# A vision tower block on one core: first rows loaded ahead of the weights over two queues, a third row pair in a room of its own, recurrence tables made in the second iteration

## The chip, the cores and the metric

The kernel runs on one core of a Trainium2 chip. Time is device microseconds of one execution; the kernel before has a median of 889.7 us over three runs (889.7, 889.79 and 886.8). One execution was taken apart by the hardware profiler: its own time is 887.4 us and its span 885.5 us.

## The reference

`x` is (8, 64, 56, 56), float32. Three blocks follow one another, the last two with a residual:

```python
t  = unfold3x3(x)                                # (8, 3136, 64*9): the nine neighbours of each pixel
h1 = relu(t @ W1 + b1)                           # 64 channels
h  = (t * sigmoid(h1 @ W2 + b2)) @ W3 + b3       # gates on the 576 unfolded channels, then the mix

xn = layernorm(h)                                # linear recurrence, 128 complex states
A  = exp(-exp(nu_log) + 1j * exp(theta_log))
u  = xn @ ((B_re + 1j*B_im) * exp(gamma_log)[:, None]).T
s  = recurrence(s[l] = A * s[l-1] + u[l])        # along the 3136 positions of an image
h  = h + real(s @ (C_re + 1j*C_im).T) + xn @ D.T

xn = layernorm(h)                                # eight experts, all of them used
w  = softmax(mean(xn, over the 8 images) @ Wr + br)
for e in range(8):
    z = relu(batchnorm1(xn @ W1[e] + b1[e]))
    z = relu(batchnorm2(z @ W2[e] + b2[e]))
    y += w[:, e] * (z @ Wo[e] + bo[e])
out = h + y
```

## The kernel before, in words

The 56 image rows are taken as 28 pairs; one pair of all eight images is 448 columns and 128 partitions (two rows of 64 channels). Work on the pairs is a pipeline over 33 iterations `it`: in iteration `it` the convolution of pair `it` is made, the gates and the mix of pair `it-1`, the first layernorm and the recurrence of pair `it-2`, the recurrence's output and the second layernorm of pair `it-3`, the experts of pair `it-4` and the output of pair `it-5`. The first 6 and the last 7 iterations are written out, those between run in a hardware loop of two iterations per turn.

Each engine has a program of its own, and semaphores join them. Nothing plans the order: within an iteration every engine works through the list that stands in its `body`, written by hand (SP at L430, POOL from L493, ACT from L616, DVE from L959, PE from L1223). An instruction that waits holds up all that stands behind it on its engine, and a DMA that an engine issues is an instruction in that list.

**Rows of x.** A pair has three tiles: `xa` (its two rows), `xb` (the rows outside of them) and `xc` (rows shifted by a column), with two rooms each. `load_x(s, q)` (L361 to L376) issues eight DMAs on SP, two for `xa`, two for `xb` and four for `xc`; from the third pair on it first waits until convolution `s-2` is done and all nine gatings of pair `s-2` are through. The convolution multiplies in halves of a float: DVE casts `xa` to `xa_hi` (`split_rows`, L1014; for the first pair L839), ACT casts `xb` to `xb_hi` (`split_outer`, L609), and POOL subtracts to make `xa_lo` and `xb_lo` (`split_x`, L485, the operations at L489 and L491).

**The start.** SP issues the logs of the recurrence, its matrices (`ssm`), the convolution weights (eight DMAs), the first pair of rows, the mix weights, the second pair and the expert weights, in that order. ACT's queue takes `consts`, the gate weights `w2raw` and `b2raw` (read twice, for both halves of the partitions) and the biases `b1col` and `b3col` (L560 to L564). ACT then makes the sine (`trig`, L566), puts the gate weights together (L575 to L584) and casts them and the convolution weights (`w_gate_hi` L586, `w_conv_hi` L588). POOL makes the low parts `w_gate_lo` (L463) and `w_conv_lo` (L467). DVE makes the decay and its powers by doubling (L781, called from the loop at L811 to L833), the chunk weights `g_in`, `ct` and `w_st` (L842 to L862), and casts the first rows at L839, behind the doublings.

**Extra work of the early iterations.** `drive` (L78) runs work ahead of an iteration's list: the lag weights (iteration 1), batch norm columns (2) and expert factors (3) on DVE and PE, and the recurrence's weights on PE (iteration 1, L1163; the transposes of `c_raw` at L1159 before all iterations need `ssm`). In DVE's list `between_weights` (L1032) stands for the chunk input weights in iteration 1 and the batch norm factors in iteration 2; PE's `expert_factors` (L1189) waits for the latter.

**Names of the steps.** On DVE: `gating(k)` multiplies gate k with a tile of x (L967), `centre`, `channel_sums`, `variance` and `normalise` make the layernorms (L921 to L955; the power between them is POOL's `rstd`, L500 and L506), `second_residual` makes `h` after the recurrence (L1030), `expert(e)` applies the router weight (L1061), `chunk_rotation`, `chunk_scan` and `state_rotation` make the recurrence (L1072, L1079, L1087), `router_sums` L1095 and `finish` L1104. On POOL: `biased_residual` (`h2c`, L513), `conv_out_low` (`h_lo`, L540), `chunk_sums` (`u`, L527) and `output_states` (`xst`, L534). On PE: `gate_product(k)` and `mix_product(k)` by the helper `mm` at L1153, `first_turn` and `second_turn` (transposes at L1261), `first_turn_back` and `second_turn_back` (L1269, from `xnt` back), `output_turn` (L1288), `weights_turn` (L1320), `weights_spread` (the matmul on `wmask` that spreads the router's weights), and `l1_pair`, `l2_pair` and `l3` for the experts. ACT's `spread_copies` makes `wbs` (L647) and `csts` (L649).

In iteration order, PE's list has `weights_turn`, `l1_pair(0)`, `l1_pair(2)`, `second_turn`, `weights_spread`, `l2_pair(0)`, `l1_pair(4)`, `first_turn_back`, `mix_product(8)`, `l2_pair(2)`, `l1_pair(6)`, `chunk_inputs`, `second_turn_back` (see the diff).

## Time and profile before

| what | value |
|---|---|
| median of three runs | 889.7 us |
| the profiled execution: its time, its span | 887.4 us, 885.5 us |
| busy share: PE, DVE, ACT, POOL | 93%, 85%, 55%, 48% |
| mean granted TensorE clock, share of full speed | 0.991 |
| moved by DMA | 34.22 MB, mean 39 GB/s |

Busy time is the part of the span in which an engine has an instruction under way. PE is TensorE, DVE VectorE, ACT ScalarE, POOL GpSimd, and SP the engine that issues most DMAs. Times are microseconds from the start of the span. In a row of the timeline the first number is the start, the second the length, and the bracket is the idle time of that engine before the instruction with what ended it; `x4` are four instructions taken together, which start at the time that stands in front. A matmul's row begins when its engine takes it up.

### The profile page before, as it was taken

What the parts mean: (1) busy time and instruction counts of PE and PEld (TensorE: products, weight loads), DVE (VectorE), ACT (ScalarE), POOL (GpSimd) and SP (SyncE); (2) the same over time, 40 slices, a digit from 0 to 9 for tenths busy, and PEclk for the clock granted to TensorE, in tenths of its full rate; (3) what the DMA queues carried; (4) which work ended last, traced back from release to release, by engine and by line L of the source; (5) the groups of instructions that cost most, each with busy time, mean ns of one, the idle gap of its engine ahead of it and who ended that gap; (6) DMA issues with size and microseconds to landing.
All of it is one profiled execution on the core that took longest, in us unless ns stands there. A gap on an engine that the chain in (4) does not pass through costs nothing.

```text
span 885.5 us, 20164 instructions
## 1 busy us (share of the span) xinstructions
PE 826.1 (93%) x6369; PEld 519.3 (59%) x6369; DVE 755.2 (85%) x1559; ACT 483.6 (55%) x921; POOL 425.4 (48%) x342
## 2 busy tenths in 40 slices
PE   0588799999999999999999999999999999999986
PEld 0455556665666566665666566656666566656542
DVE  5868798988899888988898889988898889888863
ACT  3354366555656565656655565656565665556332
POOL 2544545644555454644554455545464455443310
PEclk9999899999999999999999999999999999999999
DMA  4322222012211221022202221122102220200000
GB/s 91 77 42 43 41 43 53 12 43 53 51 22 29 51 51 36 15 51 51 51 6 45 51 51 23 29 51 51 36 15 51 51 51 10 51 5 11 13 11 21
DMA packets 131177, 34.22 MB, mean 39 GB/s; under 512 B 124318, under 2 KB 131014, under 8 KB 131142
## 3 DMA queue, kind: packets, MB, share of 16 engines
q1 hardware_dynamic: 130478, 33.32, 17.7%
q10 hardware_dynamic: 664, 0.45, 0.2%
q8 instruction: 19, 0.31, 0.1%
q14 instruction: 16, 0.13, 0.0%
HBM read 27.33 MB, written 6.42 MB: 38 GB/s over the span
## 4 chain that ended last, share of the span: by engine, by line
PE 84%; DVE 6%; issue 4%; POOL 3%; DMA 1%; ACT 1%; SPq 1%; DVEq 0%; POOLq 0%; ACTq 0%
PE bank L1153 76%; PE bank L1261 3%; PE bank L1269 3%; PE bank L1288 1%; POOL rstd L500 1%; DMA logs<-in_L_attn_gamma_log_dram 1%; PE bank L1320 1%; POOL rstd L506 1%; DMA xc<-in_x_dram 0%; DVE powers L781 0%; DVE h1s L1050 0%; DVE z L1061 0%; DVE gated L967 0%; POOL xb_lo L491 0%; DVE z L889 0%
## 5 line engine op out<-in xcount | busy, mean ns | idle before, releaser
L624 ACT ACTIVATE gate<-bank,b2col 128x448 f32<-128x448 f32 x252 | 149.8, 634 | 154.5 <-PE bank L1153 132.2
L686 ACT ACTIVATE z<-bank,c1col 128x448 f32<-128x448 f32 x224 | 126.6, 632 | 130.6 <-PE bank L1153 128.3
L1153 PE MATMUL bank<-z,w_l 64*64 64x448 f32 (+1 forms) x1344 | 192.1, 552 | 2.7 <-ACT z L686 1.6
L1061 DVE SCALAR_TENSOR_TENSOR z<-bank,nc2col,wbs 128x448 f32<-128x448 f32 x224 | 142.4, 679 | 10.0 <-PE bank L1153 5.6
L967 DVE SCALAR_TENSOR_TENSOR gated<-gate,xa 128x448 f32<-128x448 f32 x168 | 119.4, 753 | 0.1
L500 POOL TENSOR_TENSOR rstd<-varr,halfpow 112x8 f32<-112x8 f32 x28 | 82.8, 2957 | 65.2 <-DVE varr L942 65.2
L1153 PEld LDWEIGHTS bank<-z,w_l 64*64 64x64 f32 (+1 forms) x1344 | 58.2, 133 | 87.6 <-issue 64.1
L513 POOL TENSOR_TENSOR h2c<-h,csts 128x448 f32<-128x448 f32 x28 | 31.9, 1141 | 150.6 <-ACT csts L649 150.6
L1153 PE MATMUL bank<-xn,w_l 64*64 64x448 f32 x896 | 100.9, 543 | 0.1
L1153 PE MATMUL bank<-h1s,w_gate_hi 128*128 128x448 f32 x224 | 90.6, 404 | 2.7 <-ACT gate L624 2.6
L489 POOL TENSOR_TENSOR xa_lo<-xa,xa_hi 128x464 fp32r<-128x464 f32 x28 | 53.6, 1916 | 80.0 <-DVE xa_hi L1014 75.5
L1153 PE MATMUL bank<-gated,w_mixA 128*64 128x448 f32 x448 | 89.6, 540 | 0.0
L1153 PE MATMUL bank<-h1s,w_gate_lo 128*128 128x448 f32 x224 | 82.7, 369 | 0.0
L926 DVE TENSOR_REDUCE hsum<-bank 112x8 f32<-112x512 f32 x56 | 38.4, 686 | 32.7 <-PE bank L1261 32.5
L1153 PEld LDWEIGHTS bank<-gated,w_mixA 128*64 128x64 f32 x448 | 32.4, 137 | 52.2 <-issue 39.5
L1050 DVE TENSOR_TENSOR h1s<-h,h1s 64x448 fp32r<-64x448 f32 x56 | 55.5, 991 | 6.9 <-ACT h L665 5.2
L1153 PEld LDWEIGHTS bank<-xn,w_l 64*64 64x64 f32 x896 | 32.3, 132 | 40.3 <-issue 33.9
L520 POOL TENSOR_TENSOR gated_lo<-gated,gated_hi 128x448 fp32r<-128x448 f32 x28 | 40.5, 1448 | 30.5 <-ACT gated_hi L656 30.5
L527 POOL TENSOR_TENSOR u<-m_cos,m_sin 128x224 f32<-128x224 f32 x28 | 18.4, 658 | 74.3 <-DVE m_sin L1072 74.3
L1153 PEld LDWEIGHTS bank<-xn,w_in 128*128 128x128 f32 x224 | 41.3, 194 | 20.3 <-issue 17.6
L1153 PE MATMUL bank<-xn,w_in 128*128 128x224 f32 x224 | 51.3, 373 | 1.1 <-ACT xn L600 1.1
L506 POOL TENSOR_TENSOR rstd<-varr,halfpow 112x8 f32<-112x8 f32 x28 | 46.1, 1647 | 11.6 <-DVE varr L942 9.0
(223 smaller groups left out, 1673.7 us busy)
## 6 DMA issues: line engine op xcount, KB each, us to landing
xa<-in_x_dram SPq DMA_DIRECT2D x56, 112.0 KB, 3.0
out_dram<-ostage SPq DMA_DIRECT2D x56, 112.0 KB
xc<-in_x_dram SPq DMA_DIRECT2D x54, 112.0 KB, 2.8
xb<-in_x_dram SPq DMA_DIRECT2D x54, 110.0 KB, 2.9
xc<-in_x_dram SPq DMA_DIRECT2D x54, 110.0 KB, 2.9
w2raw<-in_L_tok_W_dram ACTq DMA_DIRECT2D x1, 288.0 KB
w_l<-in_L_ffn_W_dram SPq DMA_DIRECT2D x2, 128.0 KB
w_l<-in_L_ffn_Wo_dram SPq DMA_DIRECT2D x4, 64.0 KB
```

The lines of the kernel that those rows point to most:

```text
L489: nc.gpsimd.tensor_tensor(xa_lo[:], xa[:, buf], xa_hi[:].bitcast(F32), ALU.subtract).then_inc(xlo_ready, 1)
L500: nc.gpsimd.tensor_tensor(rstd[:, 0, :], varr[:, 0, :], halfpow[:], ALU.pow).then_inc(rstd_ready[0], 1)
L506: nc.gpsimd.tensor_tensor(rstd[:, 1, :], varr[:, 1, :], halfpow[:], ALU.pow).then_inc(rstd_ready[1], 1)
L513: nc.gpsimd.tensor_tensor(h2c[:].rearrange("p (b w) -> p b w", b=NB), h2[:, q, :].rearrange("p (b w) -> p b w", b=NB), middle(csts[:], 1, NB),
L520: nc.gpsimd.tensor_tensor(gated8_lo[:], gated[:, 8, :], gated8_hi[:].bitcast(F32), ALU.subtract)\
L624: nc.scalar.activation(gate[:, k % 4, :], g, ACT.Tanh, bias=b2col[:, k:k + 1], scale=0.5)\
L686: nc.scalar.activation(z1[:, k, :], g, ACT.Relu, bias=c1col[:, k // 2:k // 2 + 1])\
L926: V.tensor_reduce(hsum[:, ln, :], ht, AX_X, ALU.add).then_inc(hsum_ready[ln], 1)
L967: V.scalar_tensor_tensor(gated[:, k, :].rearrange("p (b w) -> p b w", b=NB), gate[:, k % 4, :].rearrange("p (b w) -> p b w", b=NB), 1.0, g ...
L1050: V.tensor_tensor(h1s[other[par], q, par, :], h1[halves[par], q, :], h1s[halves[par], q, par, :].bitcast(F32), ALU.subtract).then_inc(h1s_ ...
L1061: V.scalar_tensor_tensor(z2[:, k, :].rearrange("p (b x) -> p b x", b=NB), g.rearrange("p (b x) -> p b x", b=NB), nc2col[:, k % 2, k // 2:k ...
L1153: return nc.tensor.matmul(dst, lhsT, rhs, start=start, stop=stop, skip_group_check=True)
```

## The change

- At the start SP issues the first pair of rows before everything else, then `b2raw` and `w2raw`, the matrices of the recurrence, the second pair, the mix weights and the batch norm rows; it then waits for the first pair to have landed and loads the third pair into rooms of its own (`xa_home`, `xb_home`, `xc_home`, which lie in a tile that is used later), and goes on with the expert weights. ACT's queue takes the logs, the convolution weights, `consts`, and the biases as four DMAs of half the partitions.
- ACT casts `w_conv_hi` and the first `xb` before the sine and the gate weights; POOL makes `w_conv_lo` and splits the first rows before `w_gate_lo`. PE waits for the convolution's weights alone before the first convolution, for `w_gate_lo` before the first gate product, and for the mix weights before the first mix.
- DVE casts the first `xa` after the decay and makes only the first two doublings at the start. The output weights `w_st` and the rotation table (doublings 3 to 7 and `nturn`) move into iteration 1, behind the chunk input weights.
- `load_x` waits in steps: for six gatings before `xa`, for eight before `xc`, for nine before `xb`, which now comes last.
- In `body` the lists of POOL, ACT, DVE and PE are reordered.

```diff
--- before.py
+++ after.py
...
+        def x_tiles(n, r):
+
+            if isinstance(n, int) and n == 2:
+                return xa_home, xb_home, xc_home
+            return xa[:, r], xb[:, r], xc[:, :, r]
...
+                rows, outer, shifted = x_tiles(s, q)
+                early = isinstance(s, int) and s < 3
+                if not early:
 
                     after(sp, conv_done, s - 2)
-                    after(sp, gated_ready, s - 2, 9)
+                    after(sp, gated_ready, s - 2, 9, 6)
                 below = xz_view() if isinstance(s, int) and s == PAIRS - 1 else x_rows[0][s + 1]
                 above = xz_view() if isinstance(s, int) and s == 0 else x_rows[1][s - 1]
                 for half in range(2):
-                    sp.dma_start(xa[halves[half], q, :, 1:WW + 1], x_rows[half][s]).then_inc(x_in[q], 16)
-                    sp.dma_start(xb[halves[half], q, :, 0:WW - 1], (below, above)[half][:, :, 1:WW]).then_inc(x_in[q], 16)
+                    sp.dma_start(rows[halves[half], :, 1:WW + 1], x_rows[half][s]).then_inc(x_in[q], 16)
+                if not early:
+                    after(sp, gated_ready, s - 2, 9, 8)
                 for par, row in ((0, above), (1, below)):
-                    sp.dma_start(xc[0:64, par, q, :, 1:WW], row[:, :, 0:WW - 1]).then_inc(x_in[q], 16)
-                    sp.dma_start(xc[64:128, par, q], row).then_inc(x_in[q], 16)
+                    sp.dma_start(shifted[0:64, par, :, 1:WW], row[:, :, 0:WW - 1]).then_inc(x_in[q], 16)
+                    sp.dma_start(shifted[64:128, par], row).then_inc(x_in[q], 16)
+                if not early:
+                    after(sp, gated_ready, s - 2, 9)
+                for half in range(2):
+                    sp.dma_start(outer[halves[half], :, 0:WW - 1], (below, above)[half][:, :, 1:WW]).then_inc(x_in[q], 16)
...
+            load_x(0, 0)
+            sp.dma_start(b2raw[:], twice(d["L0_tok_b2"].rearrange("(c k) -> c k", k=TAPS))).then_inc(gate_in, 16)
+            sp.dma_start(w2raw[:], twice(d["L0_tok_W2"])).then_inc(gate_in, 16)
             for k, n in enumerate(("re", "im")):
                 ld("ssm", c_raw[:, k, :], d[f"L0_attn_C_{n}"])
                 ld("ssm", b_raw[:, k], d[f"L0_attn_B_{n}"])
             ld("ssm", d_raw[:, 1, :], d["L0_attn_D"])
...
             load_x(1, 1)
+            for half, col, ki in ((0, 0, 1), (0, 1, 0), (1, 0, 2), (1, 1, 1)):
...
             for k, n in enumerate(("b1", "m1", "be1", "b2", "m2", "be2", "g1", "g2", "v1", "v2")):
                 ld("ffn", praw[NQ * k:NQ * k + NQ, :], d[f"L0_ffn_{n}"].rearrange("(q e) h -> q (e h)", e=2))
+            sp.wait_ge(x_in[0], 128)
+            sp.wait_ge(pads_zeroed, FILLS)
+            load_x(2, 0)
@@ -459,13 +478,16 @@
...
-            pool.wait_ge(tok_high, 1)
-            nc.gpsimd.tensor_tensor(w_gate_lo[:], w_gate, w_gate_hi[:].bitcast(F32), ALU.subtract)\
...
+            pool.wait_ge(conv_high, 1)
             nc.gpsimd.tensor_tensor(w_conv_lo[:], w_conv[:], w_conv_hi[:].bitcast(F32), ALU.subtract)\
-                .then_inc(tok_weights, 1)
+                .then_inc(conv_low, 1)
+
+            def gate_low_weights():
+
+                pool.wait_ge(gate_high, 1)
+                nc.gpsimd.tensor_tensor(w_gate_lo[:], w_gate, w_gate_hi[:].bitcast(F32), ALU.subtract)\
+                    .then_inc(gate_low, 1)
...
-                mix_weights_once()
                 first_power()
                 last_gated_low()
                 biased_residual()
                 conv_out_low()
                 second_power()
+                split_x(it + 1, (q + 1) % 2)
+                mix_weights_once()
                 chunk_sums()
-                split_x(it + 1, (q + 1) % 2)
                 output_states()
             split_x(0, 0)
+            gate_low_weights()
             drive(pool, body, {2: batch_norms})
...
         def _(act):
+            for k, n in enumerate(("nu_log", "theta_log", "gamma_log")):
+                act.dma_start(logs[:, k:k + 1], d[f"L0_attn_{n}"].rearrange("(c k) -> c k", k=1)).then_inc(logs_in, 16)
+            for half, col, ki in ((0, 0, 1), (0, 1, 0), (1, 0, 2), (1, 1, 1)):
+                act.dma_start(w_conv[halves[half], 0:3, halves[col]], w1v[:, ki]).then_inc(conv_in, 16)
+            for par, ki in ((0, 0), (1, 2)):
+                act.dma_start(w_conv[other[par], 3, halves[par]], w1v[:, ki, 2]).then_inc(conv_in, 16)
+                act.dma_start(w_convC[:, par], w1v[:, ki, 0:2].rearrange("c kj n -> kj c n")).then_inc(conv_in, 16)
             act.dma_start(consts[:], d["consts"]).then_inc(consts_in, 16)
-            act.dma_start(w2raw[:], twice(d["L0_tok_W2"])).then_inc(gate_in, 16)
-            act.dma_start(b2raw[:], twice(d["L0_tok_b2"].rearrange("(c k) -> c k", k=TAPS))).then_inc(gate_in, 16)
...
+            for hf in halves:
+                act.dma_start(b1col[hf], d["L0_tok_b1"].rearrange("(c k) -> c k", k=1)).then_inc(bias_in, 16)
...
+            act.wait_ge(pads_zeroed, FILLS)
+            act.wait_ge(conv_in, 16 * loads["conv"])
+            nc.scalar.copy(w_conv_hi[:], w_conv[:]).then_inc(conv_high, 1)
+            x_arrived(act, 0, 0)
+            nc.scalar.copy(xb_hi[:], xb[:, 0]).then_inc(xb_split, 1)
             act.wait_ge(angles_ready, 1)
             nc.scalar.activation(trig[:], ang[:, 3, :], ACT.Sin).then_inc(trig_ready, 1)
@@ -700,10 +733,10 @@
                 tanh(1)
                 tanh(2)
                 tanh(3)
+                tanh(4)
+                output_rows()
+                square(0, b, q)
                 softmax_exp()
-                output_rows()
-                tanh(4)
-                square(0, b, q)
@@ -720,12 +753,11 @@
                 hidden(4)
                 hidden(5)
                 normalised()
-                residual()
                 hidden(6)
                 hidden(7)
+                split_outer(it + 1, r)
                 normalised_again()
-                split_outer(it + 1, r)
-            split_outer(0, 0)
+                residual()
...
             exp_of(mags[:], small[:, 24:26], 2)
+            dve.wait_ge(pads_zeroed, FILLS)
+            x_arrived(dve, 0, 0)
+            V.tensor_copy(xa_hi[:], xa[:, 0]).then_inc(x_split, 1)
             dve.wait_ge(ssm_in, 16 * loads["ssm"])
-            dve.wait_ge(pads_zeroed, FILLS)
             dve.wait_ge(trig_ready, 1)
...
+            def doublings(stages):
+
+                for m in stages:
...
+            doublings(range(1, 3))
             turn_r, turn_i, nturn_i = rot[:, 0, CH + 1:CH + 2], rot[:, 1, CH + 1:CH + 2], nturn[:]
-            V.tensor_scalar(nturn_i, turn_i, -1.0, None, ALU.mult)
...
-            x_arrived(dve, 0, 0)
-            V.tensor_copy(xa_hi[:], xa[:, 0]).then_inc(x_split, 1)
...
+            def rotation_table():
+
+                doublings(range(3, 8))
+                V.tensor_scalar(nturn_i, turn_i, -1.0, None, ALU.mult)
+
+            def output_weights():
+
+                for t in range(T):
...
+            def recurrence_tables():
+
+                chunk_input_weights()
+                output_weights()
+                rotation_table()
+
+            between = {1: recurrence_tables, 2: batch_norm_factors}
...
+                gating(0)
+                centre(0, b)
                 softmax_max()
-                centre(0, b)
-                gating(0)
                 gating(1)
                 gating(2)
                 gating(3)
-                channel_sums(0, b)
                 gating(4)
-                variance(0, b)
                 gating(5)
                 gating(6)
                 gating(7)
+                gating(8)
+                channel_sums(0, b)
                 softmax_sum()
+                variance(0, b)
                 softmax_reciprocal()
-                gating(8)
                 softmax_weights()
+                carry()
                 weights_high()
+                conv_out_low()
+                second_residual()
                 weights_low()
                 normalise(0, b)
-                conv_out_low()
-                second_residual()
                 spread_weights()
                 centre(1, y)
                 expert(0)
                 expert(1)
                 channel_sums(1, y)
                 variance(1, y)
-                carry()
-                between_weights()
                 expert(2)
                 normalise(1, y)
                 expert(3)
+                split_rows(it + 1, r)
+                between_weights()
                 chunk_rotation()
+                expert(4)
                 router_sums()
-                expert(4)
                 expert(5)
                 expert(6)
                 expert(7)
                 chunk_scan()
-                split_rows(it + 1, r)
+                finish()
                 state_rotation()
-                finish()
...
-            pe.wait_ge(tok_weights, 2)
+            pe.wait_ge(conv_low, 1)
...
-                pe.wait_ge(tok_weights, 4)
+                pe.wait_ge(gate_low, 1)
...
                     after(pe, gated_ready, a, 9, k + 1)
+                    if k == 0 and isinstance(it, int) and it == 1:
+                        pe.wait_ge(mix_halved, 2)
@@ -1422,12 +1469,12 @@
 
                 logits()
                 gate_product(0)
+                gate_product(1)
                 first_turn()
-                gate_product(1)
                 gate_product(2)
                 gate_product(3)
+                gate_product(4)
                 output_turn()
-                gate_product(4)
                 gate_product(5)
                 gate_product(6)
                 gate_product(7)
@@ -1444,15 +1491,15 @@
                 mix_product(7)
                 own_tokens()
                 states_to_output()
-                weights_turn()
                 l1_pair(0)
                 l1_pair(2)
+                weights_turn()
                 second_turn()
+                mix_product(8)
                 weights_spread()
                 l2_pair(0)
                 l1_pair(4)
                 first_turn_back()
-                mix_product(8)
                 l2_pair(2)
                 l1_pair(6)
                 chunk_inputs()
```

## Rows read from the trace of the kernel before

**Rows 1.** The page: part 1 (engines), part 5 (groups), part 6 (DMA issues)

```profile
PE 826.1 (93%) x6369; PEld 519.3 (59%) x6369; DVE 755.2 (85%) x1559; ACT 483.6 (55%) x921; POOL 425.4 (48%) x342
...
L1061 DVE SCALAR_TENSOR_TENSOR z<-bank,nc2col,wbs 128x448 f32<-128x448 f32 x224 | 142.4, 679 | 10.0 <-PE bank L1153 5.6
...
L489 POOL TENSOR_TENSOR xa_lo<-xa,xa_hi 128x464 fp32r<-128x464 f32 x28 | 53.6, 1916 | 80.0 <-DVE xa_hi L1014 75.5
...
L527 POOL TENSOR_TENSOR u<-m_cos,m_sin 128x224 f32<-128x224 f32 x28 | 18.4, 658 | 74.3 <-DVE m_sin L1072 74.3
...
xa<-in_x_dram SPq DMA_DIRECT2D x56, 112.0 KB, 3.0
```

**Rows 2.** Windows; busy us and instructions of PE, PEld, DVE, ACT, POOL

```profile
19.76:28.87 9.11, 0.00 (x0) 0.00 (x0) 8.75 (x35) 2.09 (x3) 3.89 (x2) 1.00 0.52 105
33.66:36.46 2.80, 2.80 (x8) 2.03 (x7) 2.75 (x12) 0.00 (x0) 0.95 (x1) 1.00 0.56 123
70.63:76.55 5.92, 2.57 (x14) 2.00 (x11) 5.69 (x27) 1.73 (x3) 2.06 (x2) 1.00 0.57 120
425.96:454.74 28.78, 28.78 (x227) 18.20 (x227) 25.77 (x51) 16.84 (x33) 14.91 (x12) 1.00 0.19 40
```

**Rows 3.** Timeline of the start: start us, us, engine, line, operation, [idle before]

```profile
1.18 1.12 ACTq L561 DMA_DIRECT2D w2raw<-in_L_tok_W_dram  x1
...
2.87 5.46 ACTq L563 DMA_DIRECT2D b1col<-in_L_tok_b_dram  x1
...
11.87 0.34 PE L1159 MATMUL bank<-consts,c_raw 64*128 64x64 f32 x1 [11.87 <-DMA d_raw<-in_L_attn_D_dram]
...
12.82 0.62 SPq L372 DMA_DIRECT2D xa<-in_x_dram  x1
...
17.51 0.90 SPq L376 DMA_DIRECT2D xc<-in_x_dram  x1
...
21.01 2.67 POOL L463 TENSOR_TENSOR w_gate_lo<-z,w_gate_hi 128x1152 fp32r<-128x1152 f32 x1 [14.96 <-ACT w_gate_hi L586]
21.06 2.65 DVE L781 TENSOR_SCALAR powers<-stepper 128x3 f32<-128x3 f32 x1
...
28.87 0.39 DVE L839 CAST xa_hi<-xa 128x464 fp32r<-128x464 f32 x1
...
31.75 0.71 PE L1153 MATMUL bank<-xb_hi,w_conv_hi 128*128 128x448 f32 x1 [19.44 <-POOL xb_lo L491]
```

**Rows 4.** Timeline of iterations 1 to 3, PE and DVE

```profile
40.91 0.45 PE L1153 MATMUL bank<-h1s,w_gate_hi 128*128 128x448 f32 x1
...
58.55 0.40 DVE L1014 CAST xa_hi<-xa 128x464 fp32r<-128x464 f32 x1 [5.41 <-DMA xc<-in_x_dram]
...
61.48 2.23 DVE L967 SCALAR_TENSOR_TENSOR gated<-gate,xa 128x448 f32<-128x448 f32 x4
...
96.92 0.70 PE L1261 MATMUL bank<-consts,h 128*112 128x128 f32 x4 [2.35 <-DVE h L1030]
```

**Rows 5.** Timeline inside one steady iteration, PE and DVE

```profile
439.73 0.47 PE L1153 MATMUL bank<-wmask,ehalf_r 32*128 32x448 f32 x1
...
442.32 0.45 PE L1153 MATMUL bank<-gated_hi,w_mixB_hi 128*128 128x448 f32 x1
...
443.12 0.98 PE L1153 MATMUL bank<-z,w_l 64*64 64x448 f32 x8
...
445.31 0.69 DVE L955 TENSOR_TENSOR xnt<-hcent,rstd 112x512 f32<-112x512 f32 x1 [0.49 <-POOL rstd L506]
...
446.40 0.55 PE L1269 MATMUL bank<-consts,xnt 112*128 112x112 f32 x4
```

**Rows 6.** Timeline of the last iterations, PE

```profile
845.64 0.70 PE L1288 MATMUL bank<-consts,fin 128*112 128x128 f32 x4 [1.52 <-DVE fin L1104]
...
858.60 0.57 PE L1269 MATMUL bank<-consts,xnt 112*128 112x112 f32 x4 [1.41 <-DVE xnt L955]
...
866.31 0.28 PE L1320 MATMUL bank<-consts,wtok 128*32 128x128 f32 x1 [0.81 <-DVE wtok L1007]
```

137 lines of the change are left out of this document (65 added, 72 removed).

## The prediction, made before the changed kernel was run

> **What bounds the kernel now.** I read the page first: PE is busy for 826.1 us of the 885.5 [rows 1]. Then the windows. In one steady iteration PE is busy for all of its 28.78 us, and DVE for 25.77 [rows 2]: from iteration 4 to the tail nothing can be gained but by taking matmuls away, and the change takes none. A new order of the lists can only lose there. What PE does not use lies at the ends. In the timeline of the start the first convolution matmul comes at 31.75, 19.44 after PE's work before it; what it waited for is a chain of rows that were issued from 12.82 on, then the cast on DVE at 28.87, which stood behind the doublings, then POOL's two subtractions [rows 3]. The first gate product comes at 40.91; at 58.55 DVE has waited 5.41 for the third pair of rows; at 96.92 PE has waited 2.35 for DVE's `h` [rows 4]. In the last iterations PE waits 1.52, 1.41 and 0.81 for DVE's `fin`, `xnt` and `wtok` [rows 6]. So three stages are costed, against the profiled execution's 887.4 us, which lies 2.3 under the median of 889.7. About 0.5%, 4.45 us, is what a measurement of this kernel can tell from no change.
>
> **a) The first convolution.** Eight row DMAs took 12.82 to 18.41 to issue [rows 3]; ahead of all else they run from about 0.7 to 6.3 and land 3.0 later [rows 1], at 9.3. DVE casts them at once, and from DVE's cast to the first matmul it took 31.75 − 28.87 = 2.88 [rows 3]; with the convolution weights on ACT's queue (eleven issues at about 0.65, landing, a cast, and a subtraction that I estimate at 2.67 × 512/1152 = 1.2 from the larger one [rows 3]) this path is done at about 15. But PE transposes `c_raw` first, and `ssm` now stands behind the rows, `b2raw` and `w2raw` on SP: its last issue ends at 6.3 + 0.6 + 1.1 + 5 × 0.6 = 11.0. Landing after 3.0 gives 14, the early end. Before, `w2raw` was issued at 1.18 and PE's wait for `d_raw` ended at 11.87, 10.7 later [rows 3]; with the same lag behind its new issue at 6.85 it is 17.5, the late end. I take 16, as `w2raw` again stands just ahead, though on the same queue. The first matmul then comes at 16.5, 15.2 earlier. DVE's tables `g_in` and `ct`, which the recurrence's weights on PE need, used to be ready beside the convolution and now hang on `ssm`: about 1 is lost, so the first gate product moves from 40.91 to 26.9, −14.0. The gate weights (assembled after `w2raw`, `w_gate_lo` 2.67 on POOL) are ready before that unless `w2raw` is at its late end. The mix weights and the expert weights now stand behind more rows: at 0.65 an issue 11.0 + 16 × 0.65 = 21.4 for the former, and 28 or so more issues end before 40 for the latter. They are wanted after the first gatings, past 30, and in iteration 2, at 49 (b): no cost, as long as the tables of b stand in between.
>
> The row shows `w2raw` issued at 1.18 and its followers late: PE's wait for a DMA of the other queue ended at 11.87, and `b1col`'s issue alone took 5.46 [rows 3]. The Trainium skill (DMA: Bandwidth & Descriptors, "Why a DMA increments its semaphore by 16 and not by 1") says that such a copy runs on as many engines, at most 16, as divide the outermost dimension of both sides; for `w2raw`, whose source has an outer dimension of two, that would be two engines, and all that queues behind it on these waits. By its rate for one engine I estimate 5 us for the copy, so `ssm` would land at about 14.5 and the sum would be 1 lower.
>
> **b) Iterations 1 and 2.** Before, DVE was free at 58.55 − 5.41 = 53.14 [rows 4]; now at 39.1. The third pair, in its own room, is there. DVE then does the cast (0.40 [rows 4]), the moved output weights (2.75 busy in their window [rows 2]) and the rotation table. For that the window of the doublings has 8.75 busy [rows 2], 35 instructions, 0.25 each in the mean, of which one took 2.65 beside POOL's subtraction of 2.67 [rows 3]. With 0.25 for that one the window's 9.11 becomes 6.7, which I take (5.6 if the two doublings that stay behind are most of the rest, 9.1 if it collides again). Gating 0 follows at 49.4 instead of 61.48 [rows 4]. The fourth pair now waits for six gatings of 2.23 / 4 = 0.56 each [rows 4], among which the first centring stands (two steps of about 0.68, as an expert's [rows 1]): 4.7. Its last issue begins 17.51 − 12.82 = 4.7 later [rows 3] and lands in 3.0 [rows 1]: 49.4 + 4.7 + 4.7 + 3.0 = 61.8. In iteration 2 the batch norm factors now stand behind the cast of that pair, whereas they stood ahead of it: 61.8 + 0.4 + 5.9 [rows 2] = 68.1 against 76.55, −8.4. What is late next is thus the fourth pair's rows, which the release after six gatings brings forward only in part.
>
> The row shows DVE's operation stretched to 2.65 when POOL ran at the same time [rows 3]. The Trainium skill (SBUF — State Buffer, "Who interferes with whom") says that DVE and GpSimd share a port pair under an exclusive lock; the tables would then meet POOL's splits, which run in iteration 1, and the sum would be up to 3 higher.
>
> **c) Iteration 3.** PE's 2.35 for `h` [rows 4] came from `second_residual` standing behind a normalise that waits for POOL's power; it now stands ahead of it. Between 0 and 2.35 I take 1.5. The start gives −10.0 (between −8 and −12).
>
> **d) The steady iteration.** In the order before, PE takes 446.40 − 439.73 = 6.67 from `weights_spread` to `second_turn_back`, of which `mix_product(8)` is 443.12 − 442.32 = 0.80 [rows 5]. It now stands ahead of `weights_spread`, so PE gets there in 5.87. The operand `xnt`, however, comes from `weights_spread` itself: its result is copied by ACT, POOL makes `h2c`, then `h_lo`, then the power, DVE multiplies, until 445.31 + 0.69 = 446.00, that is 6.27 after it [rows 5]. None of these steps is shortened, and POOL's order in that stretch is the same. PE then waits 0.40 (0.80 if the chain lags as much as it did at 858.60, where PE waited for `xnt` [rows 6]; 0.38 as the least). The next matmuls are in order behind it, so it is paid each time: about 24 iterations × 0.40 = +9.6. Gatings first, tanh earlier, the split of the outer rows ahead of a copy: PE is busy throughout, so these are costed at nothing; what covers them is DVE's 3 us of idle time per iteration [rows 2].
>
> **e) The tail.** `finish` now stands ahead of `state_rotation`, which meets the 1.52, and two expert pairs ahead of `weights_turn`, which meets the 0.81 [rows 6]: −3 (0 to −4).
>
> Sum: 887.4 − 10.0 + 9.6 − 3.0 = 884.0 in the scale of the profiled execution; 886.3 in that of the median. With the ends of a, b, c and e, and 0.38 to 0.5 for d, 881 to 892.
>
> **Rivals.** A: no steady loss. If `h2c` and the power come earlier by the 0.4, PE stays busy. For it: PE's 28.78 of 28.78. Against it: 6.27 is the length of a chain that begins at PE. 886.3 − 9.6 = 876.7.
>
> B, slower: POOL now splits the next rows ahead of `chunk_sums`, and DVE's scan waits for that. Behind the cast POOL has `xa_lo` with 1.92 in the mean [rows 1], `xb_lo` with about (2.88 − 0.39) / 2 = 1.25 [rows 3] and two sums of 0.66 [rows 1], 4.5 in all. DVE has, from the cast to the scan, the two operations of the rotation (0.56 each, as a gating), four expert steps of 0.68 [rows 1] and a reduction, 4.4. It decides where the splits take some tenths longer than here: then the scan, `finish` and the first gating come later, the gates' banks come free later, and PE waits as in d. With 0.40, `xa_lo` again beside DVE: 24 × 0.40 = +9.6, 895.9. Against it: DVE's 3 us of idle time, which can take up a late scan.
>
> C: the first rows are not ahead in effect. ACT casts the convolution weights after issuing the biases, and `b1col` held ACT for 5.46 [rows 3]; four half DMAs with the same trouble put the first convolution at 22 instead of 16.5: 891.8. Against it: the halves are not read twice.
>
> **How the numbers follow.** Forecast 0.50, A 0.22, B 0.15, C 0.13. The likeliest is 886.3. The range takes in A and most of B: 876 to 897. Faster by over 0.5% (under 885.3) is A with two fifths of the forecast's range, 0.42; slower (over 894.1) most of B and a little of the others, 0.18; the same 0.40.
>
> **What would show it.** Right: first convolution matmul at about 16.5, first gate product near 27, no wait of DVE for the third pair and one of about 2 for the fourth ahead of the batch norm factors; PE idle for 0.4 before `second_turn_back` in each steady iteration, released by DVE's `xnt`, and a period of about 29.2 instead of 28.78. Wrong: a period of 28.78 (A); PE idle elsewhere, with DVE's scan released by POOL (B); the first convolution after 20 (C); or a start whose gain is gone before iteration 4.

## The result and the profile after

The changed kernel takes 899.0 us (median of four runs, 897.56 to 899.71) where the kernel before took 888.6 beside it: a ratio of 1.0124, with an interval of [1.0099, 1.0148]. It is slower by 10 us. Its profiled execution has a span of 897.8 us against 885.5, 12.3 more.

The line is of the page of the changed kernel, part 1, and answers to [rows 1].

```profile
PE 835.5 (93%) x6369; PEld 524.0 (58%) x6369; DVE 708.2 (79%) x1559; ACT 480.0 (53%) x922; POOL 350.7 (39%) x346
```

PE has the same 6369 matmuls and is "busy" 9.4 longer. DVE and POOL are less busy: DVE 708.2 instead of 755.2, POOL 350.7 instead of 425.4 (part 1). On POOL it is mostly the first power, which takes 1.66 in the mean instead of 2.96, and `xa_lo`, 1.18 instead of 1.92. DVE's expert step costs the same 679 ns (part 5). A kernel can thus relieve two engines and get slower, if the third is the one that is full.

**Where the 12.3 lie.** The router's matmul on `fsum` starts once per iteration, first in iteration 4. Its start in iterations 4 and 28 cuts every run into start, steady stage (24 iterations) and tail; the numbers below are those starts, read from PE's timeline, and the span.

```
run                 it 4    it 28   span    per iteration  tail
before             105.67  796.93  885.5    28.80         88.6
after              108.48  811.13  897.8    29.28         86.7
e1 old lists       105.70  796.80  885.2    28.80         88.4
e2 mix8 back       105.41  810.34  897.2    29.37         86.9
e3 split back      105.99  829.75  916.5    30.16         86.8
e4 mix8 late       108.41  828.37  915.9    30.00         87.5
e5 turn early      107.97  805.25  894.9    29.05         89.7
e6 sine first      103.75  794.87  883.3    28.80         88.4
e7 + rotation      99.24   791.07  880.9    28.83         89.8
e8 half DMAs       100.36  792.32  880.7    28.83         88.4
e9 all three       100.45  791.53  880.1    28.80         88.6
e10 + new tail     100.33  791.46  878.1    28.80         86.6
e11 rows first     104.19  804.46  891.0    29.18         86.5
e12 e3, e5, e11    106.39  812.28  900.8    29.41         88.5
e13 table in it 0  93.91   785.00  871.7    28.80         86.7
e14 split earlier  107.41  825.52  915.2    29.92         89.7
e15 cast on ACT    104.90  802.07  890.8    29.05         88.7
```

The start is 2.8 longer (105.67 to 108.48), the steady stage 24 × 0.48 = 11.5, the tail 1.9 shorter: 12.4, which is the 12.3 of the spans but for rounding.

**The start**, timeline of the changed kernel, PE, DVE, ACT and the issues that matter (answers to [rows 3, 4]):

```profile
6.92 0.56 SPq L410 DMA_DIRECT2D w2raw<-in_L_tok_W_dram  x1
...
18.23 1.28 ACT L597 ACT_TABLE_LOAD   x1 [18.23 <-DMA w_convC<-in_L_tok_W_dram]
...
18.88 0.44 PE L1204 MATMUL bank<-consts,c_raw 64*128 64x64 f32 x2 [18.88 <-DMA d_raw<-in_L_attn_D_dram]
...
22.26 0.06 DVE L828 MEMSET lam<- 128x1 f32 x1 [9.33 <-ACT trig L601]
```

```profile
23.92 0.71 PE L1198 MATMUL bank<-xb_hi,w_conv_hi 128*128 128x448 f32 x1 [4.60 <-POOL xb_lo L514]
...
31.68 1.08 PE L1198 MATMUL bank<-ct,g_in 128*128 128x64 f32 x4 [2.24 <-DVE ct L886]
...
37.45 0.72 PE L1198 MATMUL bank<-h1s,w_gate_hi 128*128 128x448 f32 x1
...
63.95 0.74 PE L1198 MATMUL bank<-h_hi,w_gate_hi 128*128 128x448 f32 x1 [5.09 <-ACT gate L657]
...
100.20 0.70 PE L1308 MATMUL bank<-consts,h 128*112 128x128 f32 x4 [0.73 <-DVE h L1075]
```

The rows were there early, at 9.16, as predicted; what came late is all that stands behind them. ACT waited until 18.23 for the convolution weights, whose last issue was at 7.56; PE until 18.88 for the matrices of the recurrence; and DVE until 22.26, after 9.33 of idle time, for the sine, which ACT now makes behind the cast of the weights (the last of the matrices had landed at 18.75, so only the last 3.5 of that wait are for the sine alone). From the landing of the convolution weights to the first matmul there are 5.69 more: a table load and two casts on ACT, then three subtractions on POOL (1.26, 1.17 and 1.13); PE stood still for 4.60 of them. So the first convolution matmul comes at 23.92 (31.75 before), the tables `ct` hold up PE again at 31.68, and the first gate product comes at 37.45: of 7.8 won at the convolution 3.5 are left. The wait for `ct` is 2.24 of the difference; the rest is about what PE lost to the clock that it was granted after that wait, told at the end. Then iteration 1, DVE's timeline of the changed kernel:

```profile
52.08 2.95 DVE L896 TENSOR_SCALAR w_st<-ct,lam 128x128 f32<-128x128 f32 x4
55.06 1.66 DVE L900 SCALAR_TENSOR_TENSOR w_st<-ct,lam,w_st 128x64 f32<-128x64 f32 x8
...
62.55 0.62 DVE L1012 SCALAR_TENSOR_TENSOR gated<-gate,xa 128x448 f32<-128x448 f32 x1
...
75.07 0.40 DVE L1059 CAST xa_hi<-xa 128x464 fp32r<-128x464 f32 x1 [0.59 <-DMA xb<-in_x_dram]
```

From 52.08 to 62.30 DVE makes the moved tables (4.6 for `w_st`, 5.6 for the rotation), and the first gating stands behind them, at 62.55 against 61.48 [rows 4]. The wait for the third pair is gone, and the tables are in its place. PE waits 5.09 at 63.95 for the gate that this gating should have freed.

**A steady iteration** of the changed kernel, PE, with the steps of DVE that matter (answers to [rows 5]):

```profile
448.14 0.47 PE L1198 MATMUL bank<-wmask,ehalf_r 32*128 32x448 f32 x1
...
449.72 1.28 DVE L1106 SCALAR_TENSOR_TENSOR z<-bank,nc2col,wbs 128x448 f32<-128x448 f32 x2 [0.47 <-PE bank L1198]
450.36 0.60 PE L1316 MATMUL bank<-consts,xnt 112*128 112x112 f32 x4
...
451.10 0.98 PE L1198 MATMUL bank<-z,w_l 64*64 64x448 f32 x8
...
453.55 0.69 DVE L1000 TENSOR_TENSOR xnt<-hcent,rstd 112x512 f32<-112x512 f32 x1 [0.76 <-POOL rstd L529]
...
454.39 0.57 PE L1316 MATMUL bank<-consts,xnt 112*128 112x112 f32 x4
...
457.25 1.86 DVE L1106 SCALAR_TENSOR_TENSOR z<-bank,nc2col,wbs 128x448 f32<-128x448 f32 x3
...
459.66 0.24 PE L1198 MATMUL bank<-w_rt,fsum 128*56 128x16 f32 x2
...
460.06 0.27 PE L1198 MATMUL bank<-br_row,ones_row 1*56 1x16 f32 x2
```

The same places in the kernel before:

```profile
439.10 0.70 PE L1261 MATMUL bank<-consts,h 128*112 128x128 f32 x4
...
441.31 1.28 DVE L1061 SCALAR_TENSOR_TENSOR z<-bank,nc2col,wbs 128x448 f32<-128x448 f32 x2
441.95 0.60 PE L1269 MATMUL bank<-consts,xnt 112*128 112x112 f32 x4
...
451.60 0.23 PE L1153 MATMUL bank<-w_rt,fsum 128*56 128x16 f32 x2
451.76 0.27 PE L1153 MATMUL bank<-br_row,ones_row 1*56 1x16 f32 x2
```

Two gaps are new. (The columns of a timeline are start, duration, engine, line and operation, and in brackets the idle time before and what ended it.) After `first_turn_back` (450.36) `l2_pair(2)` follows at 451.10, 0.74 later, where 0.37 lay between `first_turn_back` and the next matmul before (441.95 to 442.32 [rows 5]); in the mean of the steady iterations it is 0.82. A bank is one of PE's result buffers. The second products of the experts take four of them in turn, so `l2_pair(2)` writes where `l2_pair(0)` wrote and has to wait until DVE has read that in `expert(0)` and `expert(1)`. These two end at 449.72 + 1.28 = 451.00, and PE goes on 0.10 later; in each of 21 steady iterations the distance is 0.10 or 0.11. Before, the two steps ended at 442.59, and `mix_product(8)` kept PE busy from 442.32 to 443.12, so the wait did not show.

The second gap is at the router: from its first matmul at 459.66 to the next at 460.06 there are 0.40, where every steady iteration before had 0.16. DVE's last expert steps, from 457.25 to 459.11, come late, but that the pause hangs on them is not shown: the two matmuls between which it lies take nothing from these steps. Ahead of `second_turn_back` (454.39) there is no wait for `xnt`, which ended at 453.55 + 0.69 = 454.24.

### The profile page after: what moved, and what is told of

The parts are those of the page before. It is cut to its first block, busy times and chain, and to the rows that moved or that the text cites. A ratio compares the mean times of both kernels' runs of the same rounds, so it can differ in the third digit from the quotient of the medians.

```text
span 897.8 us, 20213 instructions
## 1 busy us (share of the span) xinstructions
PE 835.5 (93%) x6369; PEld 524.0 (58%) x6369; DVE 708.2 (79%) x1559; ACT 480.0 (53%) x922; POOL 350.7 (39%) x346
## 4 chain that ended last, share of the span: by engine, by line
PE 82%; issue 6%; DVE 5%; POOL 4%; DMA 1%; ACT 1%; ACTq 1%; POOLq 0%; DVEq 0%
PE bank L1198 75%; PE bank L1316 3%; PE bank L1308 2%; PE bank L1335 1%; DMA w_convC<-in_L_tok_W_dram 1%; DVE gated L1012 1%; POOL rstd L523 1%; POOL rstd L529 1%; PE bank L1367 1%; DVE ssum L980 0%; DVE h1s L1095 0%; DVE w_st L896 0%; ACTq L587 0%; DVE xnt L996 0%; POOL gated_lo L543 0%
## 5 line engine op out<-in xcount | busy, mean ns | idle before, releaser
L657 ACT ACTIVATE gate<-bank,b2col 128x448 f32<-128x448 f32 x252 | 144.4, 633 | 179.2 <-PE bank L1198 142.1
L1198 PE MATMUL bank<-z,w_l 64*64 64x448 f32 (+1 forms) x1344 | 199.5, 552 | 7.6 <-issue 3.1
L1198 PEld LDWEIGHTS bank<-z,w_l 64*64 64x64 f32 (+1 forms) x1344 | 66.8, 133 | 89.9 <-issue 64.9
L523 POOL TENSOR_TENSOR rstd<-varr,halfpow 112x8 f32<-112x8 f32 x28 | 46.5, 1662 | 176.8 <-DVE varr L987 176.8
L1012 DVE SCALAR_TENSOR_TENSOR gated<-gate,xa 128x448 f32<-128x448 f32 x162 | 91.8, 620 | 2.5 <-ACT gate L657 1.8
L557 POOL TENSOR_TENSOR xst<-n_cos,n_sin 128x224 f32<-128x224 f32 x28 | 27.5, 982 | 91.8 <-DVE n_sin L1132 91.8
L1075 DVE TENSOR_TENSOR h<-bank,h 128x448 f32<-128x448 f32 x28 | 17.5, 624 | 55.0 <-PE bank L1198 54.9
L529 POOL TENSOR_TENSOR rstd<-varr,halfpow 112x8 f32<-112x8 f32 x28 | 46.1, 1646 | 11.5 <-DVE varr L987 8.5
L512 POOL TENSOR_TENSOR xa_lo<-xa,xa_hi 128x464 fp32r<-128x464 f32 x27 | 31.9, 1181 | 43.0 <-DVE xa_hi L1059 43.0
L1198 PE MATMUL bank<-xst,w_st 128*64 128x112 f32 x896 | 48.0, 258 | 0.0
L1198 PEld LDWEIGHTS bank<-h1s,w_gate_hi 128*128 128x128 f32 x224 | 43.2, 193 | 3.8 <-issue 0.5
```

Of the source, the lines that this page charges most:

```text
L512: nc.gpsimd.tensor_tensor(xa_lo[:], rows, xa_hi[:].bitcast(F32), ALU.subtract).then_inc(xlo_ready, 1)
L523: nc.gpsimd.tensor_tensor(rstd[:, 0, :], varr[:, 0, :], halfpow[:], ALU.pow).then_inc(rstd_ready[0], 1)
L529: nc.gpsimd.tensor_tensor(rstd[:, 1, :], varr[:, 1, :], halfpow[:], ALU.pow).then_inc(rstd_ready[1], 1)
L557: nc.gpsimd.tensor_tensor(xst[:, 0:NB], n_cos[:, 0:NB], n_sin[:, NB:], ALU.subtract).then_inc(st_ready, 1)
L657: nc.scalar.activation(gate[:, k % 4, :], g, ACT.Tanh, bias=b2col[:, k:k + 1], scale=0.5)\
L1012: V.scalar_tensor_tensor(gated[:, k, :].rearrange("p (b w) -> p b w", b=NB), gate[:, k % 4, :].rearrange("p (b w) -> p b w", b=NB), 1.0, g ...
```

## The experiments

Eight of the runs (e4, e5, e6, e8, e11, e12, e14, e15) were made once; the numbers of each are those of its one profiled execution.

### The orders against the start: e1 to e4

**e1**: all four lists put back, the new start kept.

```diff
-                split_x(it + 1, (q + 1) % 2)
-                mix_weights_once()
                 chunk_sums()
+                split_x(it + 1, (q + 1) % 2)
+                mix_weights_once()
...
-                second_turn()
-                mix_product(8)
+                second_turn()
                 weights_spread()
```

> The changed kernel with the orders of work inside an iteration (POOL, ACT, DVE and PE) put back to those of before; the new start, the third pair's own room and the stepwise loading of rows stay. Theory: the whole loss of the steady stage, 11.4 us between the logits of iterations 4 and 28, comes from the orders, so the period returns to 28.78 and the time is about 899 - 11.4 + 2 for the tail = 889. Rival 1: the stepwise loading of rows causes the loss: period 29.28, 899. Rival 2: the start has lost less than it seems, since the orders also cost time in iterations 2 and 3: below 886.

Per iteration 28.80: the whole steady loss is in the lists, and none in the stepwise loading. In the profiled execution the logits of iteration 4 come at 105.70 instead of 108.48, as early as before (105.67). It took 887.0, as the theory had it, but it is the fastest of five: the median is 892.0 (887.0 to 893.45), a ratio of 1.0066 [1.0042, 1.0090]. The mean granted clock of the profiled execution is 0.987, that of the other four 0.977 or 0.978. If PE had only its two levels, that is some 17 us more at half the rate (an estimate: 0.0095 of 890 us, divided by a half), enough for the 5. So that the lists cost 2.8 in the start as well is not shown beyond this spread; by the median the new start with the old lists is slower than the kernel before. The runs e6 to e8 below are set against this fastest execution.

**e2**: `mix_product(8)` alone back behind `first_turn_back`.

```diff
                 second_turn()
-                mix_product(8)
                 weights_spread()
...
                 first_turn_back()
+                mix_product(8)
                 l2_pair(2)
```

> The changed kernel with mix_product(8) back between first_turn_back and l2_pair(2). Theory: PE's idle 0.37 or more ahead of l2_pair(2) goes, as the 0.80 of matmuls cover the wait for the bank; 0.24 per iteration is left at the last expert step, so the period is about 29.0 and the time about 893. Rival (nothing of the loss is here): 899.

900.6 (1.0155 [1.0132, 1.0179]), 29.37 per iteration: nothing gained. PE's timeline of e2:

```profile
445.40 0.60 PE L1308 MATMUL bank<-consts,h 128*112 128x128 f32 x4
446.48 0.44 PE L1198 MATMUL bank<-wmask,ehalf_r 32*128 32x448 f32 x1 [0.48 <-DVE wts L1068]
...
449.53 0.36 PE L1198 MATMUL bank<-gated_lo,w_mixB_hi 128*128 128x448 f32 x1
449.82 0.98 PE L1198 MATMUL bank<-z,w_l 64*64 64x448 f32 x8
```

The gap ahead of `l2_pair(2)` is gone (449.82 follows the mix matmuls without one), but PE now waits for `wts` at 446.48, 1.08 after `second_turn` began at 445.40 where the kernel before needed 0.63 (439.10 to 439.73 [rows 5]). `weights_turn` had been moved behind two first pairs, so its result is late. One filler cannot cover two holes.

**e3**: the splits put back.

```diff
-                split_rows(it + 1, r)
                 between_weights()
...
                 chunk_scan()
+                split_rows(it + 1, r)
                 finish()
```

(and on POOL `split_x` behind `chunk_sums`)

> The changed kernel with split_rows back behind chunk_scan on DVE and split_x back behind chunk_sums on POOL. Theory: the last expert step on DVE comes 0.3 earlier, PE's pause ahead of the logits goes from 0.40 back to 0.16, and the period falls by 0.24 to about 29.05: about 894. Rival: the 0.24 only moves elsewhere, because PE then waits longer in the next place: 899.

918.5 (1.0357 [1.0327, 1.0386]), 30.16 per iteration. The pause ahead of the logits fell, from 0.40 to 0.27 in the mean, but a wait of 1.05 opened elsewhere. Timeline of e3:

```profile
468.46 1.20 POOL L512 TENSOR_TENSOR xa_lo<-xa,xa_hi 128x464 fp32r<-128x464 f32 x1 [3.08 <-DVE xa_hi L1059]
...
468.83 1.31 DVE L1132 TENSOR_TENSOR n_cos<-z,rot 128x448 f32<-128x448 f32 x1
...
469.62 1.53 POOL L514 TENSOR_TENSOR xb_lo<-xb,xb_hi 128x448 fp32r<-128x448 f32 x1
...
470.06 1.57 DVE L1132 TENSOR_TENSOR n_sin<-z,rot 128x448 f32<-128x448 f32 x1
...
472.26 0.63 ACT L657 ACTIVATE gate<-bank,b2col 128x448 f32<-128x448 f32 x1 [0.85 <-PE bank L1198]
...
472.79 0.58 ACT L673 COPY ostage<-bank 112x512 f32<-112x512 f32 x1
...
473.47 0.44 PE L1198 MATMUL bank<-xb_hi,w_conv_hi 128*128 128x448 f32 x1 [0.85 <-issue]
```

The state rotation's products took 1.31 and 1.57 (0.62 otherwise), because POOL's splits, at 468.46 and 469.62, had begun beside them. The first gating then comes late, `tanh(4)` waits for it (472.26), `output_rows` stands behind `tanh(4)` (472.79), and the convolution's bank is free only when that is done, at 473.37. This is the chain that the prediction's rival B named (a late scan, a late gating, late banks), but it came with the splits late, not early.

**e4**: `mix_product(8)` between `l2_pair(2)` and `l1_pair(6)`.

> The changed kernel with mix_product(8) between l2_pair(2) and l1_pair(6), that is behind the wait of l2_pair(2) and ahead of second_turn_back. If the loss is the wait for the bank that ACT's hidden(4) frees (l2_pair(2) too early behind l1_pair(4)), the wait ahead of l2_pair(2) stays at 0.37 or more and grows to about 1.1, as PE now comes there 0.8 sooner, less what hidden(4) also gains: the period stays near 29.3 and the time near 899. If the loss is the chain to xnt ahead of second_turn_back, as predicted, it is covered by the 0.80: the period is near 28.9 and the time near 890.

30.00 per iteration. The gap ahead of `l2_pair(2)` stays (458.65 to 459.38, 0.73), and nothing waits for `xnt` ahead of `second_turn_back`, though it now comes 0.8 later. PE's timeline of e4:

```profile
456.45 0.44 PE L1198 MATMUL bank<-wmask,ehalf_r 32*128 32x448 f32 x1 [0.48 <-DVE wts L1068]
...
458.65 0.60 PE L1316 MATMUL bank<-consts,xnt 112*128 112x112 f32 x4
...
459.38 0.98 PE L1198 MATMUL bank<-z,w_l 64*64 64x448 f32 x8
...
463.62 0.55 PE L1316 MATMUL bank<-consts,xnt 112*128 112x112 f32 x4
```

So the wait is for the bank, not for `xnt`; that ACT's `hidden(4)` frees it, as the expectations of e4 and e5 say, is wrong, for in every second steady iteration of the changed kernel `hidden(4)` ends only when PE has already begun, or later. The expectation of no change missed, though: the period grew by 0.7. In its place as a cover between `second_turn` and `weights_spread` `mix_product(8)` was worth something: PE waits there for `wts` (456.45), as in e2.

### The steady loss, taken together: e5, e11, e12, e14, e15

**e5**: DVE's `weights_low`, PE's `weights_turn` and `mix_product(8)` put back together.

```diff
                 weights_high()
+                weights_low()
                 conv_out_low()
                 second_residual()
-                weights_low()
...
+                weights_turn()
                 l1_pair(0)
                 l1_pair(2)
-                weights_turn()
                 second_turn()
-                mix_product(8)
...
                 first_turn_back()
+                mix_product(8)
```

> The changed kernel with three steps put back together: weights_low right behind weights_high on DVE (ahead of conv_out_low and second_residual), weights_turn ahead of l1_pair(0) on PE, and mix_product(8) behind first_turn_back. All other orders are those of the change. Theory: the steady loss comes from two holes in PE's list, behind weights_turn (wmask is made by DVE) and behind l1_pair(4) (the bank that ACT's hidden(4) frees), with only mix_product(8) left to fill one; now the first pairs fill the one and mix_product(8) the other, so only the 0.24 ahead of the logits is left: period about 29.0. Rival (the chain to xnt, or POOL's early split, sets the period): 29.3 or more.

29.05, as expected. PE's timeline of e5 has neither hole: `second_turn` to `weights_spread` 0.63, mix matmuls to `l2_pair(2)` 0.29.

```profile
444.33 0.70 PE L1308 MATMUL bank<-consts,h 128*112 128x128 f32 x4
444.96 0.47 PE L1198 MATMUL bank<-wmask,ehalf_r 32*128 32x448 f32 x1
...
448.05 0.37 PE L1198 MATMUL bank<-gated_lo,w_mixB_hi 128*128 128x448 f32 x1
448.34 0.98 PE L1198 MATMUL bank<-z,w_l 64*64 64x448 f32 x8
```

Half of the loss is thus three steps that belong together. DVE makes `wtok` late, so PE's `weights_turn` must stand late, so nothing but `mix_product(8)` is left to cover its result, and then nothing covers DVE's first two expert steps, which free the bank of `l2_pair(2)`.

Four runs went after the other 0.25. **e11** is e3 with `output_rows` ahead of `tanh(4)`:

> The kernel of e3 (changed, with split_rows and split_x back) with output_rows ahead of tanh(4) on ACT, as before the change. Theory: in e3 the convolution waited 1.05 per iteration for output_rows, which stood behind tanh(4), which waits for gating(0); DVE came to that late because the splits on POOL ran beside the state rotation (1.31 and 1.57 instead of 0.62). With output_rows first that wait goes: period from 30.16 to about 29.05, the loss left being the hole ahead of l2_pair(2). Rival: the convolution waits for something else (xb_lo): 30.1.

29.18 (from 30.16): the wait of e3 was that for `output_rows`. **e12** joins e3, e5 and e11:

> The changed kernel with e5, e3 and e11 together: weights_low and weights_turn early and mix_product(8) late, the splits late, output_rows ahead of tanh(4); what is left of the new orders is gating(0) and (8) early, the layernorm's steps behind them, finish ahead of the state rotation, residual last, and the places of first_turn and output_turn. Theory: these three are the whole steady loss: period 28.78 to 28.85. Rival: one of the others costs too: 29.0 or more.

29.41, more than e5 or e11 alone: the theory falls. With late splits DVE falls behind as in e3, its `wtok` took 1.87 instead of 0.17 beside POOL's power, and PE waits for `wmask` again. **e14** is e5 with the cast ahead of `normalise(1)`:

> The kernel of e5 (all orders of the change, but weights_low, weights_turn and mix_product(8) put back) with split_rows ahead of normalise(1) on DVE, where DVE waits 0.5 for POOL's power in any case. Theory: the 0.25 per iteration that e5 has left is the cast of 0.31 that stands ahead of the last expert steps; it now lies in that idle time, and the period falls from 29.03 to 28.78 to 28.82, PE's pause ahead of the logits from 0.40 to 0.16 to 0.2. Rival: the 0.25 comes from POOL's early splits or from another of the new orders: the period stays at 29.0.

29.92. The cast found its idle time, but POOL's split started at once and took DVE's next step with it, in e14's timeline:

```profile
460.79 1.18 POOL L512 TENSOR_TENSOR xa_lo<-xa,xa_hi 128x464 fp32r<-128x464 f32 x1
460.85 1.66 DVE L1000 TENSOR_TENSOR xnt<-hcent,rstd 112x512 f32<-112x512 f32 x1 [0.18 <-POOL rstd L529]
...
462.66 0.57 PE L1316 MATMUL bank<-consts,xnt 112*128 112x112 f32 x4 [0.56 <-DVE xnt L1000]
```

`xnt` took 1.66 instead of 0.69, and PE waited 0.56 for it. It is the only run in which the predicted wait shows in the steady stage: 0.7 per iteration in the mean. **e15** is e5 with the cast on ACT:

```diff
-                split_rows(it + 1, r)
...
                     nc.scalar.copy(xb_hi[:], x_tiles(n, buf)[1]).then_inc(xb_split, 1)
+                    nc.scalar.copy(xa_hi[:], x_tiles(n, buf)[0]).then_inc(x_split, 1)
```

> The kernel of e5 with the cast of xa made on ACT, behind that of xb and ahead of normalised_again, where ACT waits 0.5 for PE; DVE has no cast at all. Theory: the last 0.25 per iteration is that cast's 0.31 on DVE ahead of the last expert steps: the period falls from 29.03 to 28.80 or so, PE's pause ahead of the logits to about 0.2. Rival: the pause has another cause (POOL's early splits beside the expert steps, the order of the layernorm's steps): 29.0.

29.05, no change: the rival is right, the cast on DVE is not the cause. What e15 has left, read step by step against an iteration before, is a pause ahead of the logits of 0.28 in the mean (0.23 to 0.33; 0.16 before) and up to 0.15, in the mean 0.04, ahead of and at the start of the convolution. That is 0.16 of the 0.25; the rest, and which of the remaining orders causes the two, stays open.

### The start: e6 to e10, e13

These stand on e1, so that the steady stage does not blur them.

**e6**: the sine ahead of the cast of the convolution weights.

```diff
+            act.wait_ge(angles_ready, 1)
+            nc.scalar.activation(trig[:], ang[:, 3, :], ACT.Sin).then_inc(trig_ready, 1)
             act.wait_ge(pads_zeroed, FILLS)
             act.wait_ge(conv_in, 16 * loads["conv"])
```

> The kernel of e1 (new start, old orders) with ACT's sine ahead of the cast of the convolution weights. Theory: DVE's tables waited 9.33 for the sine, which stood behind a wait for the convolution weights; they now start when the matrices of the recurrence have landed, at about 19 instead of 22.3, and all up to the logits of iteration 4 comes 3 earlier (105.7 to about 102.5). Rival: the convolution itself (weights landed at 18.2) holds up the first gate product, and nothing moves.

103.75, 2.0 earlier: two thirds of what was expected, of which 1.0 shows at the first convolution (22.76). **e7** also makes the rotation table at the start, while DVE waits for the matrices:

```diff
-            doublings(range(1, 3))
+            doublings(range(1, 8))
...
-                rotation_table()
```

> As e6, and the rotation table (doublings 3 to 7 and nturn) made at the start, between the sine and the wait for the matrices of the recurrence, where DVE has nothing to do; the output weights stay in iteration 1. Theory: the tables moved into iteration 1 took 10 of DVE's time there, just where the change had saved the wait for the third pair; 5.7 of it goes, and the logits of iteration 4 come 5 to 9 earlier than in e1, at 97 to 101: time about 880, below both kernels. Rival: the fourth pair's rows or another wait then hold up iteration 2, and less than 3 is left of it.

99.24 and 882.7 (0.9947 [0.9931, 0.9964]): the logits come at 99.24, 6.5 earlier than in e1; against e6 the place of the table is worth 4.5. Up to 3.4 of this can be clock and not place, as e7 has less time at the lower rate before 99 us than e6 (13.7 against 20.5). **e8** leaves the tables alone and changes only how `w2raw` and `b2raw` are read:

```diff
-            sp.dma_start(w2raw[:], twice(d["L0_tok_W2"])).then_inc(gate_in, 16)
+            for hf in halves:
+                sp.dma_start(w2raw[hf], d["L0_tok_W2"]).then_inc(gate_in, 16)
```

> The kernel of e1 with w2raw and b2raw loaded as two DMAs of 64 partitions each instead of one that reads its source twice. If a copy with an outer dimension of two runs on two DMA engines and holds up what is queued behind it on those, the convolution weights land at about 13 instead of 18.2, PE's wait for the matrices of the recurrence ends at 14 to 15 instead of 18.8 and the first convolution comes at 19 instead of 23.8; the logits of iteration 4 come 3 to 4 earlier. If the bytes as a whole are the limit (some 120 GB/s over the first 22), all these times stay within 1.

100.36, 5.3 earlier, though PE had more time at the lower rate than in e1 (27.3 against 20.5). ACT's and PE's timeline of e8, whose PE rows stand against 18.84 and 23.79 in e1:

```profile
12.09 1.28 ACT L598 ACT_TABLE_LOAD   x1 [12.09 <-DMA w_convC<-in_L_tok_W_dram]
...
14.78 0.44 PE L1205 MATMUL bank<-consts,c_raw 64*128 64x64 f32 x2 [14.78 <-DMA d_raw<-in_L_attn_D_dram]
17.78 0.71 PE L1199 MATMUL bank<-xb_hi,w_conv_hi 128*128 128x448 f32 x1 [2.56 <-POOL xb_lo L515]
```

The same bytes, cut in two, let the matrices land 4.1 earlier and the convolution weights 6.1 (12.09 against 18.23 in the changed kernel), and let the convolution start 6.0 earlier; from that landing to the first matmul it is 5.69 in both. The Trainium skill (DMA: Bandwidth & Descriptors, "Why a DMA increments its semaphore by 16 and not by 1") says that a copy runs on as many engines as divide the outermost dimension of both sides; here that was two. The trace agrees: by its packet records, in the changed kernel the 128 packets of `w2raw` run from 9.64 to 16.87, never more than 3 at a time, and in e8 from 8.29 to 11.92, up to 18 at a time. It also shows how the queue behind is held up. Of the sixteen parts in which the transfer of `consts`, on the other queue, reports its end, fourteen were in by 10.72 and the last two at 18.54 and 18.55; in e8 the last two came at 12.60 and 12.83.

**e9** does all three, and **e10** adds the lists of the change from iteration 28 on.

```diff
+                if isinstance(it, int) and it >= 28:
+                    first_power()
...
+                else:
```

> The new start with the old orders (e1), and all three mendings of the start: w2raw and b2raw as half DMAs, the sine first on ACT, the rotation table made at the start. Theory: the gains of e7 (logits of iteration 4 at 99.24) and e8 (100.36) add up where they lie in different waits, loads and tables: logits at 94 to 96 against 105.7 in the kernel before and in e1, period 28.78, time about 877 to 879. Rival: both meet the same next wait (the fourth pair's rows, or DVE in iterations 2 and 3) and together give no more than the better one: 99, 882.

> As e9, with the orders of the change used from iteration 28 on alone, where the last pairs drain. Theory: the change's tail was 1.9 shorter from the logits of iteration 28 to the end (86.67 against 88.57), and its orders lose only where PE is full: 2 below e9. Rival: the first of these iterations still have PE full and pay the 0.5 each: within 1 of e9.

e9: 100.45, no better than e8, ratio 0.9940 [0.9917, 0.9962]. The matrices now land before the rotation table is done, and `ct` stands behind it; PE had the lower clock from 27.48 to 41.14, which begins within that wait:

```profile
31.55 1.09 PE L1194 MATMUL bank<-ct,g_in 128*128 128x64 f32 x4 [8.91 <-DVE ct L888]
```

e10: 880.0 (0.9916 [0.9882, 0.9950]), a tail of 86.6 instead of 88.6. The lists that lose in the full stage gain where PE has room, 2.0 as the theory said.

**e13** puts the table into iteration 0, behind `conv_out_low`.

```diff
-            between = {1: recurrence_tables, 2: batch_norm_factors}
+            between = {0: rotation_table, 1: recurrence_tables, 2: batch_norm_factors}
```

> As e10 (half DMAs, sine first, old orders up to iteration 27 and those of the change behind), but with the rotation table made in iteration 0, behind conv_out_low and ahead of the cast of the second rows, instead of ahead of g_in and ct. Theory: in e9 and e10 the table held up ct (PE waited 8.91 for it), in e1 and e8 it held up iteration 2; here it lies where DVE waited 2.6 to 3.7 for PE. The first gate product comes 3 or more earlier than in e9 (about 33 instead of 36.5), the logits of iteration 4 at 95 to 98, and the time is 876 to 878. Rival: the second rows' cast, now behind the table, holds up the second convolution by as much: logits at 100, 880.

873.9 us, ratio 0.9851 [0.9808, 0.9894]: faster than both kernels, and better than expected (up to 5 of it can be clock: 10.2 us at the lower rate against 20.5 in e10). PE's timeline of e13:

```profile
25.02 0.63 PE L1284 MATMUL bank<-ct,g_in 128*128 128x64 f32 x4 [2.32 <-DVE ct L929]
...
28.72 0.72 PE L1284 MATMUL bank<-h1s,w_gate_hi 128*128 128x448 f32 x1
...
35.91 0.44 PE L1284 MATMUL bank<-xb_hi,w_conv_hi 128*128 128x448 f32 x1 [2.62 <-POOL xb_lo L515]
```

The first gate product is at 28.72 and the second convolution waits 2.62 at 35.91, for the splits behind the table; the logits are at 93.91, 11.8 ahead of the kernel before.

## Why the prediction was wrong

The forecast was 886.3, in a range that ended at 897; the kernel takes 899.0. By its steps:

- **a) The first convolution failed.** The sum had the rows land at 9.3 and the first matmul at 16.5. It came at 23.92, later than the late end of the term and close to rival C's 22. Four things in it were wrong. The convolution weights were given a landing like any other, "done at about 15", though the same paragraph saw that what follows `w2raw` is late; they landed at 18.23. The matrices came at 18.88, beyond the 17.5 that was the late end. The path behind the weights, from their landing to the first matmul, was to be over before the matrices; it took 5.69 and held PE for 4.60 after them. And the sine was not costed: it moved behind a wait on ACT, and DVE stood still for 9.33, the last 3.5 of them for the sine (e6: 2.0 of the start). The rule of the Trainium skill on the doubly read copy (DMA: Bandwidth & Descriptors), which by its figures would have made the sum 1 lower, was right in kind; read for the queues behind the copy and not for the copy alone it was worth 5.3 (e8); the copy itself took 7.2 where the estimate had 5. Rival C had the time but not the cause: the biases' issues took 0.6 to 0.8 each.
- **b) Iterations 1 and 2 failed with it.** The tables were priced at 2.75 + 6.7 and cost 4.6 + 5.6, near enough; the error was to let them begin at 39.1, a gain of 14 that a) did not have; of the 12.6 by which they are late (0.40 of the cast taken in) a) makes 10.5 (37.45 against 26.9). Begun at 52.08 they just replace the wait for the third pair. (The recorded terms, 39.1 + 0.40 + 2.75 + 6.7, add up to 48.95 and not to 49.4, which changes nothing here.) That the fourth pair's rows would be late next was wrong: DVE waited 0.59 for them, at 75.07.
- **c) Iteration 3** was right in its number: PE's wait for `h` is 0.73 at 100.20 where it was 2.35, 1.6 against the 1.5 taken. The reason given, the new place of `second_residual`, is not borne out: e1, which has the old place, waits the same 0.73 there (at 97.42). That was luck, and it did not help a start that came late as a whole.
- Together the start was to gain 10.0 and lost 2.8. That is the step that failed, with a) at its root, by 12.8; with the 1.9 and 1.1 of d and e below the spans miss by 15.8. The medians miss by only 12.7 (899.0 − 886.3), as the forecast had added 2.3 for a profiled execution under its median, and that of the changed kernel, 899.7, lies 0.7 over its own. Slower, which the case is, had been given 0.18: nearly all of that stood on rival B. "A start whose gain is gone before iteration 4" stood among the signs of being wrong, without a time or a chance.
- **d) The steady stage was near in size, wrong in the chain.** Expected 24 × 0.40 = 9.6, measured 11.5. The step named, `mix_product(8)` ahead of `weights_spread`, is the one that opens the hole, but PE meets it one step earlier than predicted, at `l2_pair(2)` and a bank that DVE's expert steps free, and not at `xnt` (e4). The predicted chain, 6.27 from `weights_spread` to the end of `xnt`, measured 6.10 (448.14 to 454.24), and PE came 6.25 after `weights_spread`, behind it. That the size came near is partly luck, as the loss is made of other parts: in the mean of the steady iterations the hole adds 0.45 and the pause at the logits 0.24, and 0.28 is saved between `second_turn` and `weights_spread`. The hole could have been read from the kernel before: its two expert steps end at 442.59 and `mix_product(8)` begins at 442.32, so without it PE waits until 442.69, 0.37 (an estimate, with the 0.10 of the changed kernel). The sum did not see that `mix_product(8)` was also a cover at its new place, for a `weights_turn` that had become late (e2, e5), nor the 0.25 of the smaller waits. "Costed at nothing" for the other orders, with DVE's 3 us of idle time as cover, was too kind: that cover helps only what does not stand ahead of a wait of PE.
- **e) The tail** was to gain 3 and gained 1.9: right, at half the range.
- **Rival A** (no steady loss) is excluded. **Rival B** did not happen in the changed kernel, where DVE waits 3.4 in all for POOL's sums ahead of the scan (2.1 before); but its chain is real: e3 shows it link by link.

## What to carry to other kernels

Where one engine is full, an order of its list is a set of covers: ask of every step that is moved what it stood in front of, and count the covers left for each wait; here one group of matmuls had to cover two waits, and putting back any one step alone gained nothing or lost more. At a start, follow the transfers behind the one that is moved to the front, and every engine's wait behind those; a copy whose outer dimension is two can hold up more than its own reader. And work that is to fill idle time should be put where the idle time is after the change: the same table cost 4.5 more in iteration 1 than at the start (e7 against e6), at the start of e9 PE waited 8.91 for what stood behind it, and in iteration 0 (e13) it left a wait of 2.62.

## What was not expected of the hardware

Two operations of DVE and POOL that run side by side lengthen one another, and the later one pays: in e3 POOL's splits (1.20 and 1.53) began first and DVE's products took 1.31 and 1.57 instead of 0.62, whereas POOL's `xa_lo`, which in the kernel before begins just behind the first of DVE's products, took 1.92 in the mean [rows 1] and 1.18 in the changed one (page, part 5). The Trainium skill (SBUF — State Buffer, "Who interferes with whom") says that who issues first gets the shared ports; the runs agree.

The granted clock cost more of the start than any part of the prediction allowed for. A window of the changed kernel, with busy us and instructions of PE, PEld, DVE, ACT and POOL, the granted clock, DMA's share and GB/s:

```profile
36.00:38.00 2.00, 2.00 (x11) 1.96 (x11) 0.42 (x1) 0.00 (x0) 1.85 (x5) 0.50 0.66 145
```

After the idle time ahead of 31.68 the clock is at 0.50, the level of 1.2 GHz, until 41.81, through PE's uninterrupted work, and then at 2.4 GHz again (1.00 in the window from 42 to 44). From `ct` to the first gate product PE needed 5.77 (31.68 to 37.45); in e13, where the lower level lasts from 27.64 to 31.05, the same steps took 3.70 (25.02 to 28.72).

The column of the clock can mislead at the start of a run. For the kernel before it shows 1.00 in the first two windows of [rows 2], but the first record of the clock in that trace is at 36.52, behind both. The lengths of the matmuls tell what came ahead of it. In the kernel before, the same step of the first and of the second convolution:

```profile
32.26 0.57 PE L1153 MATMUL bank<-xb_hi,w_conv_lo 128*128 128x448 f32 x1
...
45.21 0.37 PE L1153 MATMUL bank<-xb_hi,w_conv_lo 128*128 128x448 f32 x1
```

At 32.26, after 19.44 of idle time, they follow one another 0.37 apart, at 45.21 0.21 apart. So PE made its first convolution at about the lower rate, and the same holds for the changed kernel and e13, which have 0.57 there too.

Some later waits of the start are followed by such a stretch, as from 62.29 to 69.12 in the changed kernel, around the 5.09 at 63.95; others are not, as the 1.37 at 108.48, or e13's 2.62 at 35.91. Between 16 and 112 us the records give 23.9 us at the lower level in the changed kernel, 20.5 in e1, 13.7 in the kernel before and 10.2 in e13, to which the first convolution's 3 to 5 come in each. Ten more us at half the rate, as the changed kernel has them against the kernel before, can cost up to 5 us where PE is the bound. How much of the missed start is this, and why the same wait is followed by a long stretch in one run and a short one in another, no run here separates.
